# Opening loads on two queues, another order in the first iteration, four banks in the last

**Profiler page.** The page is one execution under the profiler, slowest core; times in us unless marked ns, Lnnn a source line. Parts: engine busy times, 40 slices in busy tenths (PEclk is TensorE's granted clock), DMA queues, the critical chain, the costliest instruction groups (busy, mean ns, idle before and its releaser), DMA issues.

```text
span 415.9 us, 12394 instructions
## 1 busy us (share of the span) xinstructions
PE 396.3 (95%) x5014; PEld 362.8 (87%) x5014; DVE 263.0 (63%) x678; ACT 176.4 (42%) x356; POOL 91.9 (22%) x124
## 2 busy tenths in 40 slices
PE   7999998869999999999999999999999999969896
PEld 4998997759999999999999999999999998869786
DVE  0126578875749675786759674967497757863521
ACT  0111455523482347334653366234823474236431
POOL 3041542410223122311212031202231222221200
PEclk9999999998999999999999999999999999989999
DMA  7986765552534244422344144405342344410000
GB/s 243 410 210 190 257 145 126 139 128 52 125 94 105 57 106 100 110 67 59 99 116 105 31 122 104 103 24 132 93 100 57 82 97 103 92 33 9 10 18 25
DMA packets 43976, 44.48 MB, mean 107 GB/s; under 512 B 27040, under 2 KB 35760, under 8 KB 43920
## 3 DMA queue, kind: packets, MB, share of 16 engines
q1 hardware_dynamic: 42432, 42.72, 39.1%
q10 hardware_dynamic: 1456, 0.95, 0.8%
q0 software_dynamic: 32, 0.02, 0.1%
HBM read 20.11 MB, written 15.23 MB: 85 GB/s over the span
## 4 chain that ended last, share of the span: by engine, by line
PE 75%; DVE 8%; DMA 6%; SPq 5%; issue 3%; ACT 2%; POOLq 0%; POOL 0%; DVEq 0%; ACTq 0%
PE work_ps L758 11%; PE work_ps L909 11%; PE work_ps L896 9%; PE work_ps L870 9%; PE work_ps L772 9%; PE ot_ps L856 6%; PE s_ps L826 4%; PE pt_ps L838 4%; DMA hid<-in_pix_fine 4%; PE work_ps L784 3%; PE work_ps L782 2%; SPq L514 2%; PE work_ps L715 2%; DMA r_scratch<-arena_r 2%; DVE shifted L1186 1%
## 5 line engine op out<-in xcount | busy, mean ns | idle before, releaser
L647 POOL TENSOR_TENSOR arena_p<-arena_p,precip 85x340 f32<-85x340 f32 x64 | 48.1, 752 | 222.6 <-DVE precip L1197 222.6
L1195 DVE TENSOR_REDUCE psums<-arena_p 85x4 f32<-85x340 f32 x64 | 31.4, 491 | 43.9 <-ACT arena_p L991 43.7
L991 ACT ACTIVATE arena_p<-shifted 85x340 f32<-85x340 f32 x64 | 30.5, 486 | 66.6 <-DVE shifted L1186 66.5
L909 PE MATMUL work_ps<-w_out,hid 128*114 128x192 f32 (+1 forms) x288 | 53.0, 336 | 3.3 <-DVE x_lo L1222 2.6
L1163 DVE TENSOR_TENSOR arena_r<-work_ps,rel_bias 106x508 f32<-106x508 f32 x64 | 40.7, 678 | 19.6 <-PE work_ps L784 17.7
L870 PE MATMUL work_ps<-w_o,arena_o 128*114 128x192 f32 (+1 forms) x288 | 51.2, 327 | 1.3 <-ACT arena_o L1009 1.3
L909 PEld LDWEIGHTS work_ps<-w_out,hid 128*114 128x114 f32 (+1 forms) x288 | 47.1, 182 | 4.7 <-DVE x_lo L1222 2.9
L870 PEld LDWEIGHTS work_ps<-w_o,arena_o 128*114 128x114 f32 (+1 forms) x288 | 46.0, 178 | 1.7 <-issue 1.6
L1000 ACT COPY arena_p<-pt_ps 85x340 f32<-85x340 f32 x64 | 27.9, 437 | 44.6 <-PE pt_ps L838 44.0
L1186 DVE TENSOR_TENSOR shifted<-st_sb,smax 85x340 f32<-85x340 f32 x64 | 36.1, 564 | 2.2
L856 PE MATMUL ot_ps<-arena_p,arena_v 85*32 85x85 f32 x1536 | 35.1, 238 | 1.6 <-ACT arena_p L1000 1.6
(11 more groups left out here) (126 smaller groups left out, 808.9 us busy)
## 6 DMA issues: line engine op xcount, KB each, us to landing
r_scratch<-arena_r SPq DMA_DIRECT2D x64, 127.0 KB
arena_r<-r_scratch SPq DMA_DIRECT2D x32, 212.5 KB
arena_v<-v_tiles SPq DMA_DIRECT2D x16, 240.0 KB
arena_v<-in_w SPq DMA_DIRECT2D x4, 576.0 KB, 9.7
arena_v<-v_tiles SPq DMA_DIRECT2D x16, 144.0 KB
arena_r<-in_pix SPq DMA_DIRECT2D x4, 384.0 KB, 7.2
r_scratch<-arena_r SPq DMA_DIRECT2D x32, 43.7 KB
out_h<-y_sb SPq DMA_DIRECT2D x16, 85.5 KB
```

Source lines behind the costliest of these rows:

```text
L647: nc.gpsimd.tensor_tensor(probn[:, buf], prob[:, buf], precip[:, buf].unsqueeze(2).to_broadcast([T, HH, T]), ALU.mult).then_inc(probn_done, 1)
L909: last = nc.tensor.matmul(bank[0:rows, 0:D], hid[:, m, t0:t0 + rows], w_out[:, m, :], start=(m == 0), stop=(m == MH - 1))
```

**Old kernel.**

| | before |
|---|---|
| time, median of 3 (lowest, highest) | 417.55 us (417.31, 419.71) |
| profiled execution: its time, its span | 417.65 us, 415.9 us |
| PE busy | 396.3 us (95%) |
| DVE busy | 263.0 us (63%) |
| ACT busy | 176.4 us (42%) |
| POOL busy | 91.9 us (22%) |
| mean granted clock of TensorE | 0.992 |
| chain that ended last, by engine | PE 75%, DVE 8%, DMA 6%, SPq 5%, issue 3%, ACT 2% |

**Computes.**

```python
h = tok(x, W0, b0, W1, b1, W2, b2)                  # 64 + 16 + 4 tokens
h = jnp.concatenate([cls_tok, h], axis=1)           # 85 tokens
# attention, on layernorm(h)
q = (x @ Wq) * K ** (-0.5); k = x @ Wk; v = x @ Wv
content = jnp.einsum('bhtk,bhsk->bhts', q + r_w_bias, k)
r_k = positional_features @ Wrk
rel = relative_shift(jnp.einsum('bhtk,rhk->bhtr', q + r_r_bias, r_k))
attn = jax.nn.softmax(content + rel, axis=-1)
h = h + (attn @ v) @ Wo + bo
# feed-forward, on layernorm(h)
h = h + gelu(layernorm(h) @ in_weight.T + in_bias) @ out_weight.T
```

**Change tried.** The edit has five parts.

- Opening: the first fine pixels, the pixels of the mid tiles and the token biases are issued from ScalarE's queue and no longer from SyncE's. The rest of the early fine pixels is issued before the weights of q and k. ScalarE rounds these weights after it has issued the stores of the first tiles. TensorE streams one filler product less.
- Weights of the feed-forward layer: ScalarE rounds them within the opening products, after q and k chunk 7; GpSimd splits them ahead of the first statistics of group 1.
- Plan of the first iteration: q and k of the next group are done in slots 0 to 2 and no longer 0 to 3, its first two value products a slot earlier.
- SyncE's order in the first iteration: the moves of the three value tiles and the band stores and loads of images 0 and 1 of group 1 are alternated.
- Last iteration: its dense products take all four banks in turn, and the first down product of the last group waits for each hidden chunk by itself.

```diff
--- before.py
+++ after.py
@@ -137,12 +137,12 @@
     (7, 2): [("down", 2)],
 }
 PLAN_FIRST = {
-    (0, 0): [("qk", 0), ("qk", 1)],
-    (1, 0): [("qk", 2), ("qk", 3)],
-    (2, 0): [("qk", 4), ("qk", 5)],
-    (3, 0): [("qk", 6), ("qk", 7)],
-    (4, 0): [("v", 0)],
-    (5, 0): [("v", 1), ("bias", 0)],
+    (0, 0): [("qk", 0), ("qk", 1), ("qk", 2)],
+    (1, 0): [("qk", 3), ("qk", 4)],
+    (2, 0): [("qk", 5), ("qk", 6), ("qk", 7)],
+    (3, 0): [("v", 0)],
+    (4, 0): [("v", 1)],
+    (5, 0): [("bias", 0)],
     (6, 0): [("v", 2)],
     (6, 1): [("norm1", 0)],
     (7, 0): [("norm1", 1)],
@@ -229,7 +229,7 @@
     for q, item in product_order():
         if q in (None, 0):
             ring = tuple(range(BANKS))
-        elif q == NQ:
+        elif q >= NQ - 1:
             ring = POST_BANKS + PRE_BANKS
         else:
             ring = PRE_BANKS if item[0] in ("xt", "qk", "v", "rel") else POST_BANKS
@@ -473,16 +473,11 @@
                 sp.dma_start(w_b_raw(c0, c1), ins["w_b"][:, c0:c1]).then_inc(ld[name], 16)
 
             sp.dma_start(w_tok0, ins["w0"]).then_inc(ld["w0"], 16)
-            sp.dma_start(pix_early[:, :, 0:G * FINE], ins["pix_fine"][:, :, 0:G * FINE]).then_inc(ld["fine0"], 16)
             sp.dma_start(w_tok1, ins["w1"]).then_inc(ld["w1"], 16)
-            sp.dma_start(pix[:, 0], ins["pix"][:, 0]).then_inc(ld["pix0"], 16)
-            sp.dma_start(b_tok[:, :, :], ins["b_tok"]).then_inc(ld["btok"], 16)
-            for sub in range(1, SUB):
-                sp.dma_start(pix[:, sub], ins["pix"][:, sub]).then_inc(ld[f"pix{sub}"], 16)
             for sub in range(SUB):
                 sp.dma_start(w_tok2[:, sub], ins["w2"][:, sub]).then_inc(ld[f"w2{sub}"], 16)
+            sp.dma_start(pix_early[:, :, G * FINE:], ins["pix_fine"][:, :, G * FINE:EARLY * FINE]).then_inc(ld["fine"], 16)
             load_weights("qk", WQ, WV)
-            sp.dma_start(pix_early[:, :, G * FINE:], ins["pix_fine"][:, :, G * FINE:EARLY * FINE]).then_inc(ld["fine"], 16)
             sp.dma_start(pix_late, ins["pix_fine"][:, :, EARLY * FINE:]).then_inc(ld["late"], 16)
             sp.dma_start(w_rk, ins["w_rk"]).then_inc(ld["rk"], 16)
             sp.dma_start(windows, ins["windows"]).then_inc(ld["rk"], 16)
@@ -581,7 +576,15 @@
                     skew(q, 3)
                 if q + 2 < NQ:
                     load_quad(q + 2, q % 2)
-                if q + 1 < NQ:
+                if q == 0:
+                    move_values(1, 1, (0,))
+                    store_band(1, 0)
+                    move_values(1, 1, (1,))
+                    load_band(1, 0)
+                    store_band(1, 1)
+                    move_values(1, 1, (2,))
+                    load_band(1, 1)
+                elif q + 1 < NQ:
                     move_values(q + 1, (q + 1) % 2, range(len(TILES)))
                     skew(q + 1, 0)
                     skew(q + 1, 1)
@@ -673,8 +676,8 @@
             split(1)
             pool.wait_ge(ld["const"], 32)
             bias(0, 0, 0)
+            split(2)
             work["norm1"](1, 1, 0)
-            split(2)
             passes(iteration, tail)
 
 
@@ -689,7 +692,7 @@
             keep_streaming(3)
             for i, (kind, t) in enumerate(TOK_TILES):
                 if i == 2:
-                    keep_streaming(2)
+                    keep_streaming(1)
                 if i == 0:
                     pe.wait_ge(ld["w0"], 16)
                     pe.wait_ge(ld["fine0"], 16)
@@ -902,10 +905,12 @@
                 bank, full = take("down", q, j)
                 if q == 0 and j == 0:
                     pe.wait_ge(ld["out"], 16)
-                if j == 0:
+                if j == 0 and q < NQ - 1:
                     for m in range(MH):
                         evacuated(pe, "up", q, m)
                 for m in range(MH):
+                    if j == 0 and q == NQ - 1:
+                        evacuated(pe, "up", q, m)
                     last = nc.tensor.matmul(bank[0:rows, 0:D], hid[:, m, t0:t0 + rows], w_out[:, m, :],
                                             start=(m == 0), stop=(m == MH - 1))
                 last.then_inc(full, 1)
@@ -1059,11 +1064,15 @@
                 nc.scalar.copy(w_hi[:, c0:c1], w_a_raw[:, c0:c1]).then_inc(w_hi_done, 1)
                 nc.scalar.copy(w_bhi[:, c0:c1], w_b_raw(c0, c1)).then_inc(w_hi_done, 1)
 
+            act.dma_start(pix_early[:, :, 0:G * FINE], ins["pix_fine"][:, :, 0:G * FINE]).then_inc(ld["fine0"], 16)
+            act.dma_start(pix[:, 0], ins["pix"][:, 0]).then_inc(ld["pix0"], 16)
+            act.dma_start(b_tok[:, :, :], ins["b_tok"]).then_inc(ld["btok"], 16)
+            for sub in range(1, SUB):
+                act.dma_start(pix[:, sub], ins["pix"][:, sub]).then_inc(ld[f"pix{sub}"], 16)
+
             for i, (kind, t) in enumerate(TOK_TILES):
                 if i == REST:
                     break
-                if i == LARGE:
-                    round_weights(0)
                 act.wait_ge(tok_add, i + 1)
                 size = TOK_SIZE[kind]
                 rows = h_dram[:, FIRST_TOKEN[size]:FIRST_TOKEN[size] + GRIDS[size] ** 2, :]
@@ -1078,6 +1087,7 @@
                 for Y in range(2):
                     act.dma_start(rows[Y], tok_sb[64 * Y:64 * Y + 64, i, :]).then_inc(coarse_wr, 16)
 
+            round_weights(0)
             act.wait_ge(coarse_wr, COARSE_WRITES * 16)
             act.wait_ge(first_wr, FIRST_WRITES * 16)
             act.wait_ge(cls_wr, 16)
@@ -1096,7 +1106,8 @@
                     work[kind](q, q, n)
                 if (kind, n) == ("qk", 3):
                     round_weights(1)
-            round_weights(2)
+                if (kind, n) == ("qk", 7):
+                    round_weights(2)
             act.wait_ge(ld["bin"], 16)
             passes(iteration, tail)
```

**Outcome.** New time over old: 0.989, so faster.

| | before | changed |
|---|---|---|
| time, median (lowest, highest) | 417.43 us (417.10, 419.71) | 413.23 us (412.40, 413.79) |
| profiled execution: its time, its span | 417.65 us, 415.9 us | 412.81 us, 410.8 us |
| PE busy | 396.3 us | 394.7 us (96%) |
| mean granted clock of TensorE | 0.992 | 0.996 |
| chain that ended last: PE, DVE, DMA, SPq | 75%, 8%, 6%, 5% | 80%, 5%, 3%, not listed |

The ratio of the changed kernel to the kernel before is 0.989, with a 95% interval of 0.9854 to 0.9927: 4.2 us by the medians.

The account below looks back on a forecast made before the run. TensorE was taken as the limit over most of the span. Gains of 1.5 (opening), 3.5 + 0.7 (turn into the second iteration) and 1.3 us (last iteration) sum to 7.0 us; predicted 410.6 us, range 407.0 to 415.5 us.

Parts of the forecast that it names:

- Last iteration, forecast 1.3 us: Last iteration: the held down product waits 2.6 us with two banks; four banks let it run in that gap, 1.3 us gained.
- First iteration, forecast 3.5 + 0.7 = 4.2 us: Turn into the second iteration: earlier band store gains 3.5 of 4.85 us; q and k one slot ahead gain 0.7 us.
- up to 1.6 us of low clock: Ten microseconds from 87 us: TensorE's mean granted clock of 0.84 costs up to 1.6 us, part of the 4.85 us there.
- Opening, forecast a gain of 1.5 us: Opening: two issuing queues and the earlier place bring fine pixels and the large tile's weights forward; 1.5 us counted.
- The transfer of 16.12 us: Opening: first fine-tile pixels, issued behind 1 MB of q and k weights, said to take 16.12 us, landing at 26.19 us.
- The rival that was named: First iteration and opening: VectorE's chain sets the pace, last pixels hold the opening; about 416 us, chance within 1% 0.22.

**Why the time fell by 4.2 us, and which steps of the prediction held.**

The main cause of the measured gain is one PSUM bank (TensorE writes its products to these banks) in the last iteration. With that single bank changed in the kernel before, the time was 412.48 us against 417.56 us; with the last iteration's whole part alone it was 412.48 us as well, and with the whole change 413.23 us. In the kernel before, a down product kept for the gap behind the transpositions could not run in it, since its two-bank ring was held by the transposed rows. It waited 2.62 us for VectorE's last reads and then ran at a granted clock of 0.50, 3.64 instead of 2.11 us. With the bank changed the span behind the transposition is 3.8 us shorter. The change of the first iteration gained 2.9 us by itself, and that of the opening loads lost 2.4 us.

The prediction summed three gains to 7.0 us, and named 410.6 us. The three parts behaved unlike their sizes:

- **Last iteration, forecast 1.3 us: the right mechanism, sized far too small.** The product did move into the gap, but the step "four banks let it run in that gap: 1.3 us" counted only half of the wait of 2.6 us and nothing for the clock. The traces give 2.62 us of waiting and 3.64 - 2.11 = 1.53 us of slow matmuls, 4.15 us; of them 0.37 us comes back as a wait at the first up product for x_lo, which VectorE makes from the transposed rows. That leaves 3.8 us, and by just as much the last stretch was shorter with one bank changed. The medians of that run and of the kernel before differ by 5.1 us, with an interval from 2.4 to 7.4 us; the 1.3 us beyond 3.8 us stay unexplained (in the two traces TensorE is 1.7 us ahead before anything that was changed). The mean clock of 0.81 over 9 us stood in the profile before, and 0.19 x 9 = 1.7 us could have been added.
- **First iteration, forecast 3.5 + 0.7 = 4.2 us: held in direction, too large.** Alone it gained 2.9 us (ratio 0.9944, 0.9911 to 0.9976, that is 1.0 to 3.7 us). The waits for the band and for the queries (q_sb) went. Two steps fell short. The band's store went out 4.8 us earlier (78.08 against 82.87 us), but its load only 3.4 us (83.65 against 87.05 us), as a second third of the value moves stood between them. And the forecast took back up to 1.6 us of low clock: from 87 to 97 us the clock rose from 0.84 to 0.97, but from 80 to 90 us it fell from 1.00 to 0.83 (whether that cost time isn't shown). In those ten microseconds VectorE is busy for 9.14 us (before, 6.29 us), and TensorE waits up to 1.3 us for the probabilities, which suggests that the stretch is now VectorE's. Which share is owed to the alternated queue and which to q and k ahead was not measured.
- **Opening, forecast a gain of 1.5 us: wrong in sign.** It expected two issuing queues and the earlier place to bring the fine pixels and the large tile's weights some microseconds forward, and counted 1.5 us of that for TensorE. The step that failed is the second: TensorE hardly waited for these pixels, and what the mid pixels lose was put at nothing. The transfer of 16.12 us that the prediction goes by is not that of the first fine pixels (192 KB, landed after 4.4 us before) but that of the rest of the early ones (480 KB). The rest of the early ones did land sooner (issued at 4.41 us and 14.7 us to landing, so at 19.1 us, against 26.19 us before), but only a wait of 0.59 us had hung on them. From 9.80 to 25.64 us TensorE had been busy with mid and large tiles, and the mid pixels got later, as the large tile's weights were now in flight beside them: 11.4 us to landing in place of 7.2 us. TensorE waited 2.2 us for them. The opening alone cost 2.4 us, and the changed kernel without it took 410.56 us. The Trainium skill, "DMA: Bandwidth & Descriptors", section on queues, rings and completion order, says that each DMA engine goes round-robin between the queue rows that have work, packet by packet; by that rule a second queue takes its share from the first, and the landing times here agree. How much is owed to the second queue and how much to the weights' earlier issue (1.65 against 5.93 us) isn't shown.
- **The rival that was named** (VectorE's chain sets the pace of the first iteration and the opening stays where it was, 416 us) is borne out in part by VectorE's load in the first iteration, but that part gained 2.9 us all the same, the opening moved the wrong way, and the last iteration alone went beyond 416 us.

That the total came as near to the forecast as it did is luck: two errors partly cancelled, about 4 us too little for the last iteration against about 4 us too much for the opening and 1 us too much for the first iteration. Two small steps were not in the sum. The four-bank turn starts with a bank that a down product still holds: the first band product of the last iteration waits 0.7 us until VectorE has written y_sb (348.10 + 0.35 = 348.45 us, TensorE goes on at 348.55 us). And splitting the feed-forward weights earlier made TensorE wait 1.0 us for normalized rows. With that put back the time was 413.48 us, no gain; in the trace TensorE was 1.0 us ahead at 113 us and 0.9 us at 366 us, and then lost 1.7 us to a low clock in matmuls that the change doesn't touch. Whether the earlier split costs anything stays open.

**What to carry to other kernels.**

When a product is put into a gap, check that the bank it writes isn't held by the very instructions that make the gap: one spare bank for it was worth as much as four for all (412.48 us each). Before loads are spread over a second queue, look whether the DMA engines are already busy throughout; if they are (DMA share 1.03 here from 10 to 20 us), the loads needed first must still go first: here two queues put the weights beside the pixels, and it cost 2.4 us. Price a gap of TensorE by the slow matmuls after it too, which stand in the granted clock of that stretch.

**What the runs showed of the hardware that was not expected.**

Gaps of about the same length at the same place did not always bring the clock down. After 2.18 us without work at 13.24 us, the changed kernel ran its next 12 matmuls in 2.22 us; after 1.98 us, the kernel with the opening alone changed took 3.50 us for them. Nor does it take a long gap. Behind waits of 0.53 and 0.49 us for ScalarE, at 382 and 384 us, 12 matmuls took 3.86 us in the changed kernel with the feed-forward weights split where they had been (mean clock 0.57 from 384 to 388 us); behind waits of 0.53 and 0.50 us the changed kernel took 2.18 us for the same matmuls, at a clock of 1.00. What decides it isn't shown by these runs.

In one stretch a lower clock did not show in the time at all. In 80 to 90 us TensorE was busy for 8.01 us both in the changed kernel and in the changed kernel with its opening loads put back; the mean granted clock was 0.83 in the first and 1.00 in the second, whose row this is:

```profile
80.00:90.00 10.00, 8.01 (x136) 7.21 (x135) 9.13 (x28) 3.70 (x9) 3.27 (x5) 1.00 0.60 145
```

Yet from the first transposition (40.27 and 37.96 us) to that of group 0's rows of the second norm (112.67 and 110.86 us) the first took 72.40 us and the second 72.90 us. VectorE was busy for over 9.1 of the 10 us in both. The kernel before itself spread from 415.72 to 420.43 us over 25 executions on one chip.
